# Last expert layer: rows that carry token, weight and output row; residual, layer norm and scatter to the output in every sorted tile

**Profile.** How to read it: one execution, slowest core, us unless ns; L and a number is a source line. 1 busy time by engine, 2 the same in 40 slices (tenths; PEclk the granted TensorE clock), 3 DMA queues, 4 the chain that set the end, 5 groups by cost and what they waited for, 6 DMA issues and landing times. The chain is left out here.

```text
span 1872.1 us, 39070 instructions
## 1 busy us (share of the span) xinstructions
PE 1570.4 (84%) x14056; PEld 853.9 (46%) x14057; DVE 1323.7 (71%) x1786; ACT 1243.0 (66%) x2270; POOL 492.8 (26%) x692
## 2 busy tenths in 40 slices
PE   5999999999979999999999999499996547605870
PEld 4555555555533443444434434377762213305860
DVE  3777777777689999999999985345545686432446
ACT  2777777777728988998899989388875850402221
POOL 0222222222361001001011210299980322051006
PEclk8999999999959999999999999799997668857995
DMA  2021100000031100110010100254520000402013
GB/s 77 21 84 62 45 17 18 22 17 17 17 98 42 31 12 4 30 21 4 18 31 17 35 4 2 42 98 90 84 54 14 0 0 0 163 32 75 24 31 86
DMA packets 49483, 72.03 MB, mean 38 GB/s; under 512 B 9368, under 2 KB 29728, under 8 KB 48864
## 3 DMA queue, kind: packets, MB, share of 16 engines
q1 hardware_dynamic: 44256, 64.30, 14.1%
q0 software_dynamic: 5120, 6.30, 1.4%
HBM read 34.52 MB, written 9.57 MB: 24 GB/s over the span
## 5 line engine op out<-in xcount | busy, mean ns | idle before, releaser
L972 DVE TENSOR_REDUCE m_half_max<-m_pairs 128x2 f32<-128x1024 f32 x512 | 588.0, 1216 | 13.8 <-PE m_pairs L808 13.2
L903 ACT ACTIVATE m_probs<-m_ring 128x512 f32<-128x512 f32 x1024 | 542.9, 597 | 79.9 <-PE m_ring L825 63.7
L387 DVE TENSOR_REDUCE a_neg_max<-a_scores 128x1 f32<-128x1024 f32 x257 | 310.5, 1215 | 90.8 <-PE a_scores L314 90.8
L375 ACT ACTIVATE a_probs<-a_scores,a_neg_max 128x1024 f32<-128x1024 f32 x256 | 285.4, 1115 | 123.3 <-DVE a_neg_max L387 123.3
L840 PE MATMUL m_acc<-m_probs,m_v_aug 128*32 128x256 f32 (+1 forms) x4032 | 327.0, 397 | 0.0
L825 PE MATMUL m_ring<-m_q_max,m_k 32*128 32x512 f32 x1024 | 318.4, 499 | 3.8 <-DVE m_q_max L986 2.7
L808 PE MATMUL m_pairs<-m_k,m_q 32*128 32x512 f32 x1024 | 264.3, 514 | 13.4 <-DVE m_half_max L972 9.5
L314 PE MATMUL a_scores<-a_q,a_k_own 64*128 64x512 f32 x516 | 260.1, 620 | 6.5 <-ACT a_probs L375 5.6
L314 PE MATMUL a_scores<-a_q,a_k_other 64*128 64x512 f32 x516 | 258.6, 620 | 0.6
L825 PEld LDWEIGHTS m_ring<-m_q_max,m_k 32*128 32x128 f32 x1024 | 146.7, 183 | 217.3 <-ACT m_probs L903 109.5
L422 POOL TENSOR_TENSOR a_scaled<-values,a_inv 128x128 f32<-128x128 f32 x256 | 102.6, 401 | 389.0 <-DVE a_inv L405 258.3
(11 more groups left out here) (262 smaller groups left out, 1993.0 us busy)
## 6 DMA issues: line engine op xcount, KB each, us to landing
e_gates<-sorted_results SPq DMA_DIRECT2D x64, 256.0 KB, 7.7
a_k_other<-a_k_own SPq DMA_DIRECT2D x66, 128.0 KB
m_k<-m_k_init SPq DMA_DIRECT2D x8, 512.0 KB, 3.9
m_q<-xT SPq DMA_DIRECT2D x8, 512.0 KB, 4.4
sorted_tokens<-xT SPq DMA_DIRECT2D x5, 512.0 KB, 6.0
f_sorted_rows<-sorted_tokens SPq DMA_DIRECT2D x10, 256.0 KB, 4.9
sorted_results<-f_out SPq DMA_DIRECT2D x10, 256.0 KB, 2.2
e_w<-e_w_dram SPq DMA_DIRECT2D x1, 2064.0 KB, 8.0
```

Of the source, the lines that this page charges most:

```text
L375: nc.scalar.activation(probs[:, g, :], scores[:, slot(h * G + g), :], ACT.Exp, bias=neg_max[:, g:g + 1], accum_out=total[:, g:g + 1]).then ...
L387: nc.vector.tensor_reduce(neg_max[:, i % G:i % G + 1], scores[:, slot(i), :], AX, ALU.max, negate=True).then_inc(max_done, 1)
L903: nc.scalar.activation(probs[:, u % SLOTS, head, :], ring[:, bank, :], ACT.Exp, scale=0.5).then_inc(ring_taken, 1)
L972: nc.vector.tensor_reduce(half_max[:, pair // PAIRS % 2, at:at + 2], pairs[:, pair % 2, :, :], AX, ALU.max).then_inc(pair_taken, 1)
```

**Timings so far.**

- median of 3 runs: 1876.66 us (1872.73 to 1882.01)
- profiled execution: 1874.33 us, span 1872.1 us
- busy in the span: PE 84%, DVE 71%, ACT 66%, POOL 26%
- granted TensorE clock, mean: 0.917
- in the stretch 1720 to 1740 us: PE 17.55, DVE 9.90, ACT 4.71, POOL 0.00 us busy; granted clock 1.00
- in the stretch 1660 to 1680 us: PE 0.00, DVE 0.00, ACT 0.00, POOL 15.32 us busy; granted clock 0.50
- load of four sorted tiles (256 KB), issue to landing: 4.9 us

**Computes.**

```python
logits = einsum('bsd,ed->bse', x, gate_w) + gate_b
scores = softmax(logits)
topk_scores, topk_idx = top_k(scores, 2)
dispatch = einsum('bsk,bske->bse', topk_scores, one_hot(topk_idx, 8))
for i in range(8):
    wi = w_flat[:, i:i + 1]
    h = relu(einsum('nd,hd->nh', x_flat * wi, w1[i]) + b1[i])   # 512 hidden
    y = einsum('nh,dh->nd', h, w2[i]) + b2[i]
    out = where(wi > 0, y, out)
x = layernorm(x + out)
```

**Change tried.** A row in the sorted buffer is now a record of 136 words: the token unweighted, its gate, and the number of its row in the output. Padding records hold zeros and a row number behind the real output. GpSimd prepares the padding in SBUF, ahead of the DMAs that clear the buffer. The weighting moves into the expert stage (four tiles at a time, VectorE), the turning is done chunk by chunk, two chunks ahead of its use, and the hardware loop is written out. ScalarE takes three of the four hidden quarters, VectorE one, and weights have three buffers. The output bias is added by GpSimd to the residual instead of by a matmul. Each tile is normalized as it is ready (bn_stats and bn_aggr on VectorE, logarithm and exponential on ScalarE, subtraction and scaling on GpSimd) and scattered to the output rows by an indirect DMA; the stage that fetched the results back is gone.

```diff
+RECORD = D + 8
...
+                sp.wait_ge(blank_set, 1)
                 for c in range(SORT_TILES // 8):
                     sp.dma_start(scratch[c * 8 * TILE:(c + 1) * 8 * TILE, :].rearrange("(t p) d -> p t d", p=TILE),
-                                 zeros.rearrange("p (t d) -> p t d", d=D)).then_inc(cleared, 16)
+                                 blank[:, c * 8:(c + 1) * 8, :]).then_inc(cleared, 16)
                 sp.wait_ge(cleared, 16 * (SORT_TILES // 8))
...
+                nc.vector.memset(records[:, :, D + 2:], 0.0).then_inc(recorded, 1)
+                nc.vector.tensor_copy(records[:, :, D + 1].bitcast(U32), rows_of_out[:, 0:TILES]).then_inc(recorded, 1)
...
-                reduce(weight, gate, ALU.add)
+                nc.vector.tensor_reduce(records[:, :, D], gate[:, :, :], AX, ALU.add).then_inc(recorded, 1)
...
-                for c in range(TILES // PER):
-                    part_of = slice(c * PER, (c + 1) * PER)
-                    nc.vector.tensor_tensor(rows[:, part_of, :], x_tok[:, part_of, :],
-                                            weight[:, part_of].unsqueeze(2).broadcast_to([TILE, PER, D]),
-                                            ALU.mult).then_inc(rows_done, 1)
...
+                nc.gpsimd.memset(blank[:, :, :], 0.0).then_inc(blank_zero, 1)
+                pool.wait_ge(blank_zero, 1)
+                nc.gpsimd.tensor_copy(blank[:, :, D + 1].bitcast(U32), rows_of_out[:, TILES:]).then_inc(blank_set, 1)
                 pool.wait_ge(cleared, 16 * (SORT_TILES // 8))
+                pool.wait_ge(copied, len(GROUPS))
+                pool.wait_ge(recorded, 3)
                 pool.wait_ge(slots_done, 1)
                 for t in range(TILES):
-                    if t % PER == 0:
-                        pool.wait_ge(rows_done, t // PER + 1)
                     nc.gpsimd.indirect_dma_start(scratch, bass.IndirectOffsetOnAxis(ap=slots[:, t:t + 1], axis=0),
-                                                 rows[:, t, :], None).then_inc(scattered, 16)
+                                                 records[:, t, :], None).then_inc(scattered, 16)
                 pool.wait_ge(scattered, 16 * TILES)
...
+    BY_ACT = 3
+    CHUNKS = SORT_TILES // PER
+    RING = 4
+    SLOTS = 3
...
+                def turn(c):
+                    pe.wait_ge(weighted_done, c + 1)
                     if c >= 2:
                         pe.wait_ge(xs_done, c - 1)
                     for t in range(PER):
+                        last = nc.tensor.transpose(turned[:, c % 2, t, :], weighted[:, c % 2, t, :], ident)
                     last.then_inc(turned_done, 1)
+                def up(t):
+                    pe.wait_ge(xs_done, t // PER + 1)
+                    pe.wait_ge(fetched, t + 1)
+                    if t >= 2:
+                        pe.wait_ge(low_done, t - 1)
+                        pe.wait_ge(high_done, t - 1)
                     for f in range(HIDDEN):
+                        to = low_ps[:, t % 2, f * TILE:(f + 1) * TILE] if f < BY_ACT else \
+                            high_ps[:, t % 2, (f - BY_ACT) * TILE:(f - BY_ACT + 1) * TILE]
+                        last = nc.tensor.matmul(to, weights[:, t % SLOTS, f * D:(f + 1) * D],
+                                                xs[:, t // PER % SLOTS, t % PER, :], start=True, stop=True)
                     last.then_inc(up_done, 1)
+                def down(t):
+                    e = pe.value_load(tile_expert[0:1, t:t + 1], min_val=0, max_val=E - 1)
+                    if t >= 2:
+                        pe.wait_ge(total_done, t - 1)
+                    pe.wait_ge(low_done, t + 1)
                     for f in range(HIDDEN):
+                        if f == BY_ACT:
+                            pe.wait_ge(high_done, t + 1)
+                        hidden = low[:, t % 2, f, :] if f < BY_ACT else high[:, t % 2, f - BY_ACT, :]
+                        last = nc.tensor.matmul(out_ps[:, t % 2, 0:D], hidden, w2[:, ds(e, 1), f, :]
+                                                .rearrange("p a n -> p (a n)"), start=(f == 0), stop=(f == HIDDEN - 1))
                     last.then_inc(down_done, 1)
+                turn(0)
+                turn(1)
+                up(0)
+                for t in range(SORT_TILES):
+                    if t % PER == 2 and t // PER + 2 < CHUNKS:
+                        turn(t // PER + 2)
+                    if t + 1 < SORT_TILES:
+                        up(t + 1)
+                    down(t)
             @block.scalar
             def _(act):
+                def copy(c):
                     act.wait_ge(turned_done, c + 1)
+                    if c >= SLOTS:
+                        act.wait_ge(up_done, (c - SLOTS + 1) * PER)
+                    nc.scalar.activation(xs[:, c % SLOTS, :, :], turned[:, c % 2, :, :], ACT.Copy).then_inc(xs_done, 1)
+                def invert(t):
+                    act.wait_ge(mean_var_done, t + 1)
+                    nc.scalar.activation(log_var[:, t % RING:t % RING + 1], mean_var[:, t % RING, 1:2], ACT.Ln,
+                                         bias=eps[:, :]).then_inc(log_done, 1)
+                    act.wait_ge(log_done, t + 1)
+                    if t >= RING:
+                        act.wait_ge(normed_done, t - RING + 1)
+                    nc.scalar.activation(inverse[:, t % RING:t % RING + 1], log_var[:, t % RING:t % RING + 1], ACT.Exp,
+                                         scale=-0.5).then_inc(inverse_done, 1)
+                act.preload_act_table_set("natural_log_exp_and_others")
+                act.wait_ge(eps_set, 1)
+                copy(0)
+                copy(1)
+                for t in range(SORT_TILES):
+                    if t % PER == 3 and t // PER + 2 < CHUNKS:
+                        copy(t // PER + 2)
+                    act.wait_ge(up_done, t + 1)
+                    if t >= 2:
+                        act.wait_ge(down_done, t - 1)
+                    for f in range(BY_ACT):
+                        last = nc.scalar.activation(low[:, t % 2, f, :], low_ps[:, t % 2, f * TILE:(f + 1) * TILE], ACT.Relu,
+                                                    bias=weights[:, t % SLOTS, HIDDEN * D + f:HIDDEN * D + f + 1])
+                    last.then_inc(low_done, 1)
+                    if t >= 2:
+                        invert(t - 2)
+                invert(SORT_TILES - 2)
+                invert(SORT_TILES - 1)
             @block.vector
             def _(dve):
+                def fetch(t):
+                    e = dve.value_load(tile_expert[0:1, t:t + 1], min_val=0, max_val=E - 1)
+                    if t >= SLOTS:
+                        dve.wait_ge(low_done, t - SLOTS + 1)
+                        dve.wait_ge(high_done, t - SLOTS + 1)
+                    nc.vector.tensor_scalar(weights[:, t % SLOTS, :], w1[:, ds(e, 1), :].rearrange("p a n -> p (a n)"), 1.0,
+                                            None, ALU.mult).then_inc(fetched, 1)
+                def weigh(c):
+                    dve.wait_ge(loaded[c], 16)
+                    if c >= 2:
+                        dve.wait_ge(turned_done, c - 1)
+                    of = slice(c * PER, (c + 1) * PER)
+                    nc.vector.tensor_tensor(weighted[:, c % 2, :, :], records[:, of, 0:D],
+                                            records[:, of, D:D + 1].broadcast_to([TILE, PER, D]),
+                                            ALU.mult).then_inc(weighted_done, 1)
+                def activate(t):
+                    dve.wait_ge(up_done, t + 1)
+                    if t >= 2:
+                        dve.wait_ge(down_done, t - 1)
+                    for f in range(BY_ACT, HIDDEN):
+                        at = f - BY_ACT
+                        last = nc.vector.tensor_scalar(high[:, t % 2, at, :], high_ps[:, t % 2, at * TILE:(at + 1) * TILE],
+                                                       weights[:, t % SLOTS, HIDDEN * D + f:HIDDEN * D + f + 1],
+                                                       0.0, ALU.add, ALU.max)
+                    last.then_inc(high_done, 1)
+                def add(t):
+                    dve.wait_ge(biased_done, t + 1)
+                    if t >= RING:
+                        dve.wait_ge(normed_done, t - RING + 1)
+                    dve.wait_ge(down_done, t + 1)
+                    nc.vector.tensor_tensor(total[:, t % RING, :], out_ps[:, t % 2, 0:D], biased[:, t % RING, :],
+                                            ALU.add).then_inc(total_done, 1)
+                def spread_of(t):
+                    dve.wait_ge(total_done, t + 1)
+                    nc.vector.bn_stats(stats[:, t % RING, :], total[:, t % RING, :]).then_inc(stats_done, 1)
+                def aggregate(t):
+                    dve.wait_ge(stats_done, t + 1)
+                    if t >= RING:
+                        dve.wait_ge(normed_done, t - RING + 1)
```

(248 more changed lines are left out.)

30 lines of the change are left out of this document (2 added, 28 removed).

**Forecast.** GpSimd was taken to bound the loop at about 2.8 us a tile. Scatters end near 1698, 8 us lead in, the loop's 112 us reach 1818, the last tile 1825; timed run put at 1832 us, range 1812 to 1860.

**Effect.** The edit saved 2.4% of the run time.

| | before | after |
|---|---|---|
| median of 4 runs each | 1876.22 us (1872.73 to 1882.01) | 1836.09 us (1828.0 to 1836.16) |
| ratio, 95% interval | | 0.9757 (0.9725 to 0.979) |
| span of the profiled execution | 1872.1 us | 1834.2 us |

The changed kernel is 40 us faster, 4 us above the predicted 1832 us. First lines of its page: the span, the busy time by engine, and the chain of work that ended last, by engine (PE is TensorE, PEld its weight loads, DVE VectorE, ACT ScalarE, POOL GpSimd).

What follows compares the result with a forecast made beforehand.

Steps and rivals of the forecast that it cites:

- The stage's price: Behind the loop: the gathers and last layer norm go, about 52 us for the gather stage.
- The turning: Ahead of the loop: ten separate transposes go; first load, weighting, transpose and first up-projection take 8 us after scatters end near 1698.
- The pace of the loop: Loop over 40 tiles: GpSimd sets about 2.8 us a tile, 112 us in all, against 100 us before.
- the normalization: GpSimd's new work per tile in the loop: normalizing 128x128, estimated at 0.4 us.
- GpSimd's addition: GpSimd's new work per tile in the loop: an addition of 128x128, 0.40 us.
- the register load of GpSimd: Per tile in the loop: adds up to 0.9 us if it costs what VectorE's does.
- the scatter with its issue: GpSimd's indirect DMA per tile in the loop: 0.96 us plus 0.30 us of issue.
- VectorE's list: VectorE's copy, statistics, addition and bias per tile in the loop: 2.3 to 2.8 us.
- The sum: Scatters near 1698, then 8 us, loop to 1818, last tile to 1825; timed run put at 1832 us.
- the last tile's statistics, scatter and landing: Behind the loop: 6 to 7 us, from 1818 to 1825.
- The way to slower: In the loop: GpSimd's waits starve TensorE to 0.50 clock, 40 tiles take 165 us, 1885 us; slower given 0.04.

**Why the forecast held, and which of its terms were wrong.**

**The main cause.** The kernel is faster because the stage that fetched the results back and normalized them is gone. With that stage alone taken out and its work left undone, the kernel before took 0.9752 of the former time (the changed kernel 0.9757). It ended 4.1 us after its last group of down-projection matmuls instead of 56.1, a saving of 52.0 us; of it the changed kernel keeps 42.7, since its own tail (statistics, normalization and scatter of the last tiles) makes the end 13.5 us behind those matmuls. The 9.8 us gained ahead of the loop and the 8.7 lost in it nearly cancel.

**The stage's price.** The prediction counted about 52 us for the gathers and the layer norm behind the loop, from the first gather to the end. That was right: TensorE had no work beside it, and its 32 gathers followed each other at the pace of their issue, 1.31 us apart.

**The turning.** The ten separate groups of turning matmuls were named but not priced apart. From the last scatter to the first up-projection took 20.9 us before and 11.2 after; 9.8 us were gained there, close to the start that the prediction assumed (scatters landed by 1698, first up-projection 8 us later; that is 11.7 us behind the last scatter's start).

**The pace of the loop.** The prediction said that GpSimd would set it, at 2.8 us a tile, slower than the 2.5 us of before. It is 2.81 us, and that GpSimd sets it was shown by moving the normalization to VectorE: a tile then took 2.23 us, the kernel 1809.16 us (ratio to before 0.9618, against 0.9757 of the changed kernel), and GpSimd waited for VectorE instead of the other way round. The loop gives back 8.7 us of the gain (109.5 us from the first up-projection to the last down-projection, 100.8 before).

**The terms of that pace were mis-sized, and their errors cancelled.** The prediction took 0.40 us for GpSimd's addition, which took 0.46, and as much for the normalization, which took 0.80. It allowed the register load of GpSimd up to 0.9 us; with the load taken out, a tile still took 2.81 us, so it cost nothing. For the scatter with its issue it had 1.26 us; 0.28 + 1.26 were measured. That these add up to the forecast 2.8 us is luck. VectorE's list, put at 2.3 to 2.8 us, was about 1.5 us of busy time a tile (10.3 to 10.9 us in 20), and nothing hung on it. The 0.9 us were read off VectorE's idle time ahead of its weight copy in the old loop. There the load was placed behind two semaphore waits and showed as 0.92 us of idle; in the new loop it is placed ahead of the waits, and VectorE stands idle 0.36 us ahead of the copy. That the placement alone makes the difference was not tested.

**The sum.** Forecast 1832 us, measured 1836.09 (1828.0 to 1836.16), inside 1812 to 1860. The sum itself ended at a span of 1825 us, which makes 1827 us for the timed run, as that is 2 us longer than the span; the forecast stands 5 us above it without a term of its own. The span came out 9 us above the sum, at 1834.2, in two places. The prediction allowed 6 to 7 us for the last tile's statistics, scatter and landing; 6.2 us passed from the start of the last scatter alone, and GpSimd still had four tiles to scatter when TensorE began its last matmuls. Loop and tail together took 109.47 + 13.47 = 122.94 us, where the prediction had 112 and 6 to 7. The other place is ahead of the last layer. Within that layer the gain was 43.8 us, where the span's sum had 47. In the profiled pair the code ahead of the change started its last layer 5.9 us later than before; that start varied by 8 us among the profiled executions of five kernels that do the same work up to there, and no run here shows it to be an effect of this change. So the closeness of the forecast is in part luck too.

**The way to slower.** It would have needed TensorE at half clock all through the loop. The granted clock was 1.00 from 1720 to 1820 us, with TensorE busy for 16.1 to 17.5 us of every 20.

**What to carry to other kernels.**

A stage that runs alone at the issue pace of one queue can be worth most of its length when its work can be spread over a loop (42.7 of 52.0 us at the end of this kernel); but the engine that takes that work must then fit the loop's period, so add up its list from rows of the same operation, not of a similar one. A register load need not cost anything: GpSimd's, placed ahead of the waits of its consumer, cost nothing here (whether the place is the reason was not tested). After such a move look at who waits for whom again: moving one operation of 0.80 us off the pacing engine gained another 1.4% of the first kernel's time here.

**What the runs showed of the hardware.**

GpSimd and VectorE held each other up. In the sort stage of the changed kernel, GpSimd's filling of the padding and a tiny conversion on VectorE started together (timeline):

```profile
1630.38 4.63 POOL L1972 MEMSET q_blank<- 128x5440 f32 x1 [28.75 <-POOLq L101]
...
1630.62 4.44 DVE L1913 CAST q_records<-e_order 128x32 uint32<-128x32 f32 x1
```

The conversion of 32 numbers a partition took 4.44 us and ended with the memset; a conversion of the same size, but with its results side by side and not 136 words apart, takes 0.18 us in both kernels. The Trainium skill, page SBUF — State Buffer, section "Who interferes with whom", says that such a conversion can take the port pair that VectorE shares with GpSimd, and that whichever comes second waits until the first is through; this trace agrees (4.44 us within the memset's 4.63). It cost little, as the first scatter came only 0.6 us later, counted from the weight load.

In the loop the length of a scatter goes with VectorE's weight copy. These are two scatters of neighbouring tiles and the copies beside them:

```profile
1723.04 1.07 POOL L2216 DMA_INDIRECT out_dram<-f_normed,f_records  x1 [0.28 <-POOL f_normed L2213]
1723.80 0.54 DVE L2138 TENSOR_SCALAR f_weights<-e_w 128x516 f32 x1 [0.48 <-DVE f_high L2156]
...
1725.63 0.43 DVE L2138 TENSOR_SCALAR f_weights<-e_w 128x516 f32 x1 [0.39 <-DVE f_high L2156]
1725.72 1.27 POOL L2216 DMA_INDIRECT out_dram<-f_normed,f_records  x1 [0.28 <-POOL f_normed L2213]
```

The 32 scatters that began about 0.1 us behind the start of a copy took 1.25 to 1.28 us; the other eight, which began with no copy running, took 1.05 to 1.07; one of these lies in the middle of the loop (1776.42), where the copy began 0.25 us later than the scatter. With GpSimd's register load taken out both groups stayed as they were, and with the normalization on VectorE no scatter began behind the start of a copy and all 40 took 0.96 to 1.00 us. The Trainium skill, page SBUF — State Buffer, section "SBUF: two separate sides", says that GpSimd can't write the descriptors of its DMAs while VectorE runs an operation in a mode that takes the port pair which the two share. The 0.2 us fit that; that the weight copy is such an operation no run here shows.
